# A four-bank score ring, whole sums and earlier squares in the last 11 steps of an attention kernel

### What does this kernel compute?

```python
x = x + _L0_attn_a_ref(_layernorm(x), qkv_w, qkv_b, proj_w, proj_b)   # softmax attention, rope on q and k
x = x + _L0_ffn_ref(_layernorm(x), W_r, W_k, W_v, mu_r, mu_k)
x = x + _L0_attn_b_ref(_layernorm(x), w_qkv, w_proj, b_proj)          # linear attention
x = x + _L0_ffn_ref(_layernorm(x), W_r, W_k, W_v, mu_r, mu_k)

# the feed-forward block; x_prev is x one token earlier
xr = mu_r * x + (1.0 - mu_r) * x_prev
xk = mu_k * x + (1.0 - mu_k) * x_prev
r = jax.nn.sigmoid(xr @ W_r)
k = xk @ W_k
out = r * (jnp.square(jax.nn.relu(k)) @ W_v)
```

### What does the change do?

The ring gets a fourth bank (bank 3, `B_CTX`, which held scores for maxima until step 244) from step 245 on. In these 11 steps both halves of the sums are issued ahead of the scores of heads 0 and 1. In the list of VectorE "square 0" and "square 1" come ahead of "mix 1" and "mix 2"; "square 0" thereby also comes ahead of "apply 6". "ht 2" goes from index 10 to index 11 on TensorE and ScalarE.

```diff
--- before.py
+++ after.py
@@ -54,13 +54,13 @@
 
 
 
-LATE_PE = {7: [("ht", 0)], 8: [("ht", 1)], 9: [("rk", 0)], 10: [("v", 0), ("ht", 2)], 11: [("rk", 1)], 12: [("v", 1)],
+LATE_PE = {7: [("ht", 0)], 8: [("ht", 1)], 9: [("rk", 0)], 10: [("v", 0)], 11: [("ht", 2), ("rk", 1)], 12: [("v", 1)],
            13: [("ht3", 0), ("rk", 2)], 14: [("v", 2)]}
-LATE_ACT = {7: [("ht", 0)], 8: [("ht", 1)], 9: [("gate", 0)], 10: [("ht", 2)], 11: [("gate", 1)],
+LATE_ACT = {7: [("ht", 0)], 8: [("ht", 1)], 9: [("gate", 0)], 11: [("ht", 2), ("gate", 1)],
             13: [("ht3", 0), ("gate", 2)]}
 LATE_DVE = {5: [("stats", 4), ("apply", 4)], 6: [("stats", 5), ("apply", 5)],
-            7: [("constants", 0), ("mix", 0), ("stats", 6)], 8: [("mix", 1), ("apply", 6)], 9: [("square", 0)],
-            10: [("add", 0), ("stats", 7)], 11: [("mix", 2), ("square", 1), ("apply", 7)], 12: [("add", 1), ("stats", 8)],
+            7: [("constants", 0), ("mix", 0), ("stats", 6)], 8: [("square", 0), ("mix", 1), ("apply", 6)],
+            10: [("add", 0), ("stats", 7)], 11: [("square", 1), ("mix", 2), ("apply", 7)], 12: [("add", 1), ("stats", 8)],
             13: [("square", 2), ("apply", 8)], 14: [("add", 2), ("stats", 9)], 15: [("apply", 9)]}
 
 NORMS = [(0, i) for i in range(CHUNKS)] + [(which, i) for which in (1, 2) for i in range(CHUNKS - 1)]
@@ -137,6 +137,9 @@
 
 
 LAST_ITEM = ("att", CHUNKS)
+
+
+WIDE_RING = TOTAL - LEAD
 
 
 def ring_places():
@@ -307,6 +310,11 @@
         RING0 = len(start_keys)
         place = {key: i for i, key in enumerate(start_keys + ring_places())}
 
+        wide_from = place[("scores", *divmod(WIDE_RING, STEPS), 0)]
+        narrow = [B_RING + i % SCORE_BANKS for i in range(len(place))]
+        wide = [narrow[wide_from + i] for i in range(SCORE_BANKS)] + [B_CTX]
+        banks = [narrow[i] if i < wide_from else wide[(i - wide_from) % len(wide)] for i in range(len(place))]
+
         def ring(key, plus=1):
 
             return place[key] + plus
@@ -316,7 +324,11 @@
             return 16 * UT * sum(m % 2 == n % 2 for m in range(first, n + 1))
 
         def bank(key):
-            return B_RING + place[key] % SCORE_BANKS
+            return banks[place[key]]
+
+        def uses_ahead(key):
+
+            return [i for i in range(place[key]) if banks[i] == bank(key)]
 
 
         @block.sync
@@ -893,8 +905,11 @@
 
 
             def ring_free(key):
-                if ring(key, 1 - SCORE_BANKS) > 0:
-                    pe.wait_ge(ring_used, ring(key, 1 - SCORE_BANKS))
+                ahead = uses_ahead(key)
+                if ahead:
+                    pe.wait_ge(ring_used, ahead[-1] + 1)
+                elif bank(key) == B_CTX:
+                    pe.wait_ge(pair_used, 2 * TOTAL)
 
             def max_scores(g, pr):
 
@@ -985,10 +1000,12 @@
                 ahead = g + LEAD
                 if g >= LAG:
                     sums(g - LAG, 0)
+                if g >= WIDE_RING:
+                    sums(g - LAG, 1)
                 scores(n, kt, (0, 1))
                 if ahead < UNITS * STEPS:
                     max_scores(ahead, 1)
-                if g >= LAG:
+                if LAG <= g < WIDE_RING:
                     sums(g - LAG, 1)
                 scores(n, kt, (2, 3))
                 if ahead + 1 < UNITS * STEPS:
```

### Where does the old version spend its time?

How to read it: one execution, slowest core, us unless ns; L and a number is a source line. 1 busy time by engine, 2 the same in 40 slices (tenths; PEclk the granted TensorE clock), 3 DMA queues, 4 the chain that set the end, 5 groups by cost and what they waited for, 6 DMA issues and landing times. The chain is left out here.

```text
span 719.8 us, 19094 instructions
## 1 busy us (share of the span) xinstructions
PE 679.7 (94%) x7859; PEld 266.7 (37%) x7862; DVE 666.7 (93%) x776; ACT 626.4 (87%) x1160; POOL 257.7 (36%) x630
## 2 busy tenths in 40 slices
PE   7679899999999999999999999999999999998876
PEld 4443233333333333333333333333333333345655
DVE  7799799999999999999999999999999999885477
ACT  5549799999999999999999999999999999965345
POOL 7858747677114211411141114111421141221331
PEclk9999999999999999999999999999999999999999
DMA  4001212000000000000000000000000000000002
GB/s 128 9 16 31 45 38 52 17 16 17 16 17 17 16 16 16 17 16 16 17 17 16 17 16 17 17 16 16 17 16 16 17 17 8 9 2 1 1 1 59
DMA packets 50246, 14.93 MB, mean 21 GB/s; under 512 B 45680, under 2 KB 49904, under 8 KB 50160
## 3 DMA queue, kind: packets, MB, share of 16 engines
q1 hardware_dynamic: 50160, 13.72, 8.7%
HBM read 2.29 MB, written 1.05 MB: 5 GB/s over the span
## 5 line engine op out<-in xcount | busy, mean ns | idle before, releaser
L1340 DVE TENSOR_REDUCE mpart<-ps 128x2 f32<-128x1024 f32 x512 | 581.7, 1214 | 15.9 <-PE ps L912 15.7
L706 ACT ACTIVATE probs<-ps 128x512 f32<-128x512 f32 x1024 | 554.3, 595 | 27.9 <-PE ps L977 12.6
L927 PE MATMUL ps<-probs,vt 128*32 128x256 f32 x4096 | 327.6, 392 | 2.2 <-ACT kn_raw L695 2.1
L977 PE MATMUL ps<-qb,kb 64*128 64x256 bf16 x2048 | 204.9, 276 | 7.0 <-DMA qb<-qn_raw 5.1
L912 PE MATMUL ps<-kb,qa 64*128 64x512 bf16 x1024 | 196.4, 381 | 5.9 <-ACT kb L622 3.4
L977 PEld LDWEIGHTS ps<-qb,kb 64*128 64x128 bf16 x2048 | 60.0, 94 | 220.0 <-ACT probs L706 191.5
L927 PEld LDWEIGHTS ps<-probs,vt 128*32 128x32 f32 x4096 | 80.9, 108 | 148.1 <-issue 75.9
L496 POOL TENSOR_SCALAR negm<-mpart 128x8 f32<-128x8 f32 x32 | 7.9, 246 | 264.3 <-DVE mpart L1340 264.3
L912 PEld LDWEIGHTS ps<-kb,qa 64*128 64x128 bf16 x1024 | 50.2, 94 | 30.7 <-ACT kb L622 3.9
L489 POOL TENSOR_TENSOR excess<-mpart,negm 128x8 f32<-128x8 f32 x96 | 19.5, 204 | 90.4 <-DVE mpart L1340 85.1
L539 POOL TENSOR_TENSOR rsum<-first_raw,negone 128x32 f32<-128x32 f32 x7 | 38.2, 5458 | 0.0
(11 more groups left out here) (126 smaller groups left out, 388.4 us busy)
## 6 DMA issues: line engine op xcount, KB each, us to landing
x<-x_dram SPq DMA_DIRECT2D x4, 256.0 KB, 6.0
qb<-qn_raw SPq DMA_TRANSPOSE x64, 2.4
out_dram<-x SPq DMA_DIRECT2D x4, 256.0 KB, 2.3
qa<-qn_raw SPq DMA_TRANSPOSE x62, 2.4
w<-w_dram SPq DMA_DIRECT2D x1, 641.0 KB, 7.4
kb<-kn_raw SPq DMA_TRANSPOSE x32, 2.4
w<-w_dram SPq DMA_DIRECT2D x1, 384.0 KB, 5.3
kc<-k_dram SPq DMA_DIRECT2D x1, 192.0 KB, 2.8
```

Of the source, the lines that this page charges most:

```text
L706: act.activation(probs[:, j % PROBS, :], ps[:, bank(key), :], ACT.Exp, scale=SCALE).then_inc(ring_used, 1)
L927: last = pe.matmul(ps[32 * h:32 * h + 32, B_OUT, cols], vt[:, 2 * s + half, HQ * quad_of(n) + h, :], probs[:, j % PROBS, half * QW:(half + ...
L977: last = pe.matmul(ps[:, bank(key), half * QW:(half + 1) * QW], kb[rows, 2 * quad_of(n) + h // 2, tile * P:(tile + 1) * P], qb[rows, n % 2 ...
L1340: dve.tensor_reduce(mpart[:, n % 2, t, 2 * pr:2 * pr + 2, j], ps[:, B_PAIR + 2 * pr:B_PAIR + 2 * pr + 2, :], AX.X, ALU.max).then_inc(pair_ ...
```

### How fast was the old version?

| | us |
|---|---|
| median of 3 runs | 723.85 |
| lowest, highest | 722.33, 724.2 |
| profiled execution, its own time | 721.71 |
| its span | 719.8 |
| TensorE busy in the span | 679.7 (94%) |
| VectorE busy | 666.7 (93%) |
| ScalarE busy | 626.4 (87%) |

### What happened to the run time?

The kernel now needs 0.6% less time.

| | before | after |
|---|---|---|
| median, us | 722.33 (7 runs) | 718.53 (7 runs) |
| lowest, highest | 721.38, 724.2 | 716.53, 721.22 |
| span of the profiled execution | 719.8 | 716.2 |

The ratio is 0.994, 95% interval 0.9924 to 0.9957: 3.1 to 5.5 us faster.

The account below looks back on a forecast made before the run. From 628.5 us to the loop's end TensorE's own queue was taken to bound the kernel. Terms of 1.6 + 0.9 - 0.6 made it 1.9 us earlier: 721.9 us predicted, between 720.3 and 723.3.

Parts of the forecast that it names:

- the price of a step: Steps 249 to 254: the fourth bank gives 0.18 us each, 1.1 us less some 0.2; steps 245 to 248 give nothing.
- no new wait follows: Add 0 on VectorE ends near 637.4, just before r and k of chunk 1 want it: no new wait.
- Removing the wait for the squared activations: Product v 0 on TensorE waits 1.60 us for VectorE's square 0; with square 0 first, all 1.60 us go.
- The half sums ahead of the last exponentials: Step 255: a further half of the sums, 0.57 us, stands ahead of the exponentials that end the loop.
- The feared way to a slower kernel: ScalarE becomes late: 11 steps lose 0.39 us each, 4.3 against 1.6 won, 726.5 us; slower by over 0.3%: 0.06.

Follow-up runs that it names:

- a second comparison: The changed kernel run again with no edit, against the kernel before: median 719.92 against 722.98 us, ratio 0.9959 (0.9945 to 0.9973).

### Why was the prediction wrong?

The direction and the main mechanism were right; the size was too small, and the result fell 1.8 us below the range. The step that failed is the price of a step: 0.18 us were taken for what each of six steps gains, and 0.42 were measured. A second step, that no new wait follows, failed the other way and hid part of this.

**Main cause of the outcome.** The four changes act in the last 11 steps of the attention loop: VectorE squares the activations of a chunk of the feed-forward block earlier, one turning of a chunk moves a step on, the ring of score banks gets a fourth bank, and the products of probabilities and values (the sums) are issued in one piece (whole) ahead of the scores and not in two (split). In these steps the stretch from the end of VectorE's maxima to the last exponentials shrank from 33.06 to 30.30 us (30.32 in a second trace), 2.76 us. With the new order of the jobs alone it was 31.34, 1.72 less than before; the faster steps on top of it brought the other 1.04. The tail behind it took 66.83 to 66.87 us in every trace, so all of that reached the end. The first step with products of the feed-forward block starts 8.64 us into the stretch in both timelines; the rest adds up so: the 1.60 us for which the last product of the first feed-forward chunk waited for the squared activations is gone; six steps are shorter by 0.42 us each, 2.52; two new waits of 0.46 us take 0.92; and whole sums ahead of the last exponentials take 0.43. That is 1.60 + 2.52 - 0.92 - 0.43 = 2.77.

**Removing the wait for the squared activations: right.** Forecast: squared ahead of other work of VectorE, they are ready before TensorE wants them, 1.60 us. With only the order of the jobs changed the stretch was 31.34 us, 1.72 less than before, and the kernel took 0.998 of the time (0.9964 to 0.9995). With the old order and everything else changed no gain was shown (0.9992, 0.9975 to 1.0008): that product waited 2.44 us instead and started at the same place in the stretch (16.20 against 16.19 us). So the two steps ahead of it, 0.42 us faster each, only lengthened the wait.

**What a step saves: the term that was mis-sized.** The forecast took 0.18 us a step, the wait for a ring bank, 1.1 in all, less 0.2. The step really went from 1.96 to 1.54 us, 0.42. The missing 0.24 comes from the grouping, which the forecast priced at nothing: eight matmuls of sums last 0.57 us to the next line, so two groups make 1.14, but sixteen in a row take 1.00; four of scores last 0.32, but eight take 0.54. A sign of it stood in the trace of the kernel before: there four scores last 0.24 us to the next line when other scores of the same tile and type follow (615.26 to 615.50 us) and 0.32 when sums follow. Each change between the two kinds costs about 0.12 us, and whole sums have two fewer. With the sums split again and the fourth bank kept a step took 1.79 us, which parts the 0.42 into 0.18 and 0.24. The Trainium skill, "TensorEngine Tiling (Array Packing)", section Key Properties, says that changing the tiling mode drains TensorE. The kinds here do differ in their tiles (the scores use 64 rows, the sums 32 columns), so a price for each change agrees with it; but they differ in number type too (bf16 and f32), and no run changed the tiles alone.

**No new wait for the residual add: wrong.** The forecast had VectorE's first residual add end just before TensorE wanted its bank for the next chunk's product. With each step another 0.24 us shorter TensorE came first and waited 0.46 us, and again one chunk later. Together with the later start of the last exponentials this is why whole sums gave nothing in the end: with them the stretch was 30.30 us, with split sums and the fourth bank 30.36.

**The half sums ahead of the last exponentials: nearly right.** Forecast 0.57 us, measured 0.43 (1.43 against 1.00 us from the start of the last step, 255, to its exponentials): eight more matmuls of sums joined to the first eight take 0.43 and not 0.57.

**What the forecast did not have at all: the clock behind the wait.** It priced the wait at its own length, 1.60 us, from one trace, in which the granted clock was 1.00 behind it. A second trace of the unchanged kernel has the same wait with a clock of 0.50 for some 3 us right behind it, and the stretch is 34.59 instead of 33.06 us. So in that execution wait and dip together took 1.60 + 1.53 us. Of the three traces with a wait of 1.60 us or more at this product two show the dip, of the five without it none. The mean clock of the whole execution was 0.991 to 0.993 in 24 of 35 executions of the kernel before (mean time 723.4) and higher in 11 (721.3), but so low in only 2 of 19 of the changed one. That is a loose sign, since the clock also dips in the first 120 us of every trace, and one execution with the wait filled had a mean of 0.992 and 1.00 in all of the stretch. On average the 19 executions took 719.4 us and the 35 took 722.8, 3.4 us less, 0.6 more than the 2.76 of the traces at full clock; that this 0.6 is the dip is an estimate and not shown. With the wait filled by matmuls on constant data low mean clocks fell to 4 of 12 executions, yet the time was 0.9991 of before (0.9974 to 1.0008). Ahead of the stretch the traces of the same instructions differ by up to 2.9 us, so a single pair of spans (719.8 and 716.2) can't be read as the gain: 0.82 us of its 3.6 was chance.

**What put the result outside the range.** The measured median, 718.53 us, lies 3.4 us under the forecast of 721.9. Three things add up to that. The forecast subtracted from 723.85 us, a median of three; seven runs gave 722.33, which is 1.5. The stretch shrank by 2.76 us where 1.95 were forecast, which is 0.8. And the medians of the seven runs differ by 3.8 us, 1.0 more than the stretch; this part stays open, and a second comparison (12 runs against 35) gave only 3.0 us, with 2.0 to 4.0 as its interval. From 723.85 even the right 2.76 us would have given 721.1, inside the range: that the result left it is owed more to the starting point and to which executions were drawn than to the mis-sized step.

**The feared way to a slower kernel** was that exponentials starting 0.57 us later in each step make ScalarE late. From the first step with such products on it did not occur: TensorE's jobs left ScalarE idle for 0.57 to 0.73 us ahead of the exponentials of each step from 249 on.

### What carries over to other kernels?

When one engine works through a fixed list, look for the wait whose end another engine's order sets, and move that first; making the steps ahead of it faster only lengthens the wait (here from 1.60 to 2.44 us). Price a regrouping of matmuls from how long groups of each size take to the next line, not from the stall alone, and then walk the partner engine's list again at the new speed, since the next wait stands close behind. A TensorE wait may cost more than its length, so look at several executions before taking its clock as given; and compare two kernels over a stretch between two marks that both have, since what lies outside it may differ by more than the change.

### What did the runs show of the hardware?

The granted clock fell from 1.00 to 0.50 (2.4 to 1.2 GHz) behind a TensorE wait of 1.60 us in one trace of a kernel and stayed at 1.00 behind the same wait in another. Behind a wait of 2.44 us, in the kernel with the old order and the fourth bank, it also fell. In the five traces without such a wait it was 1.00 all through the stretch. The Trainium skill, "TensorE: Matmul & The Clock Gate", section What's actually happening, says that a clock gate sets the rate by how busy the engine has been of late; the two traces with the dip agree, with 0.50 behind the wait and 1.00 again some 3 us of work later. Why the same wait brings it in one execution and not in another was not tried.

A change of TensorE between f32 matmuls of 128 rows by 32 columns and bf16 ones of 64 rows by 128 columns cost about 0.12 us: groups of 8, 4, 8 and 4 took 1.79 us and groups of 16 and 8 took 1.54.
